# Five PSUM banks for cross attention, three for the experts, in a fixed-order decoder layer

**Profiler page.** One profiled execution on the slowest core, in us unless ns is written; L12 is line 12 of the kernel. 1 busy time (PEld: TensorE's weight loads), 2 busy tenths in 40 slices (PEclk: granted clock), 3 DMA queues, 4 the chain that ended last, 5 costly groups with the idle time before them and its releaser, 6 DMA issues. The chain is left out here.

```text
span 402.9 us, 9963 instructions; the slowest of 8 cores (400.3 to 402.9 us)
## 1 busy us (share of the span) xinstructions
PE 368.3 (91%) x3040; PEld 316.5 (79%) x3040; DVE 345.5 (86%) x1438; ACT 266.8 (66%) x872; POOL 210.8 (52%) x343
## 2 busy tenths in 40 slices
PE   1968899999999999999998898759998999999897
PEld 0957788788887989887896668537988897899796
DVE  4699998998999988989999775677998899898593
ACT  2663699846878577696699788554665765685141
POOL 0298468764677546479677880734063316206013
PEclk9979999999999999999999999967999999999999
DMA  7950300020002000000200102010001000000000
GB/s 184 311 153 0 81 1 2 3 78 2 2 2 80 2 2 2 2 2 2 40 30 2 28 0 105 26 39 12 3 26 29 26 22 18 27 2 2 27 2 26
DMA packets 10543, 14.11 MB, mean 35 GB/s; under 512 B 5020, under 2 KB 7932, under 8 KB 10364
## 3 DMA queue, kind: packets, MB, share of 16 engines
q1 hardware_dynamic: 10492, 13.49, 12.0%
HBM read 11.70 MB, written 1.05 MB: 32 GB/s over the span
## 5 line engine op out<-in xcount | busy, mean ns | idle before, releaser
L459 POOL TENSOR_TENSOR s_sm<-s_sm,s_rinv 128x512 f32<-128x512 f32 x64 | 67.6, 1079 | 28.4 <-DVE s_rinv L925 28.3
L622 ACT ACTIVATE s_sm<-s_sm,s_nm 128x256 f32<-128x256 f32 x128 | 63.8, 505 | 6.2 <-DVE s_nm L916 6.1
L916 DVE CUSTOM_DVE_ANT_0 s_sm<-s_ps,s_mb 128x256 f32<-128x256 f32 x128 | 48.1, 419 | 6.9 <-PE s_ps L957 3.2
L1535 ACT ACTIVATE w_raw<-w_raw,nmx 128x120 f32<-128x120 f32 x112 | 42.9, 386 | 8.7 <-DVE nmx L1764 7.7
L1908 PE MATMUL x_ps<-x_x2th,wh 128*128 128x256 f32 (+1 forms) x136 | 40.7, 300 | 1.6 <-DVE x_x2tl L1643 1.5
L636 ACT ACTIVATE s_pt<-s_ps 128x512 f32<-128x512 f32 x64 | 36.8, 594 | 5.9 <-PE s_ps L1136 5.6
L1136 PE MATMUL s_ps<-idn,s_sm 128*128 128x128 f32 x256 | 38.0, 278 | 1.1 <-ACT s_pt L636 1.1
L1477 POOL TENSOR_TENSOR x_hrl<-x_hf,x_hrh 128x256 fp32r<-128x256 f32 x32 | 22.9, 735 | 30.7 <-ACT x_hrh L1591 30.1
L1908 PE MATMUL x_ps<-x_x2tl,wh 128*128 128x256 f32 (+1 forms) x136 | 38.5, 283 | 0.0
L1908 PE MATMUL x_ps<-x_x2th,wl 128*128 128x256 f32 (+1 forms) x136 | 38.5, 283 | 0.0
L957 PE MATMUL s_ps<-s_pt,s_va 128*64 128x256 f32 x256 | 34.0, 390 | 1.3 <-DVE s_nm L916 0.7
(11 more groups left out here) (237 smaller groups left out, 1270.5 us busy)
## 6 DMA issues: line engine op xcount, KB each, us to landing
w_raw<-in_w SPq DMA_DIRECT2D x8, 385.0 KB, 5.0
s_sm<-in_w SPq DMA_DIRECT2D x2, 512.0 KB, 7.5
s_pt<-in_w SPq DMA_DIRECT2D x2, 512.0 KB, 7.7
w_raw<-in_w SPq DMA_DIRECT2D x1, 1024.0 KB, 6.5
s_pt<-in_w SPq DMA_DIRECT2D x2, 384.0 KB, 7.4
s_g1t<-in_w SPq DMA_DIRECT2D x2, 384.0 KB, 9.5
x<-in_x SPq DMA_DIRECT2D x1, 768.0 KB, 11.0
kbd<-front_r SPq DMA_DIRECT2D x48, 15.0 KB, 1.8
```

The costliest lines, as they stand in the source:

```text
L459: nc.gpsimd.tensor_tensor(two, two, rinv[:, u % DEEP, 2 * j:2 * j + 2].unsqueeze(2) .broadcast_to([P, 2, L]), ALU.mult).then_inc(pr_ready[ ...
L622: ins = nc.scalar.activation(sm[:, u % DEEP, h, :], sm[:, u % DEEP, h, :], ACT.Exp, bias=nm[:, u % DEEP, h:h + 1], scale=-1.0, accum_out=r ...
L916: ins = nc.vector.tensor_tensor_reduce(out=sm[:, u % DEEP, h, :], in0=fb.bank(s)[:, i * L:(i + 1) * L], in1=mb[:, t, :], scale=-SCALE, sca ...
L1535: ins = nc.scalar.activation(lm[:, t, h, :], lm[:, t, h, :], ACT.Exp, bias=nmx[:, t, h:h + 1], scale=-1.0, accum_out=sm[:, t, h:h + 1])
```

**Old kernel.**

| what | value |
|---|---|
| median of 3 runs | 404.93 us (404.4 to 439.12) |
| profiled execution: its time | 404.69 us |
| its span on the slowest core | 402.9 us (cores 400.3 to 402.9) |
| PE busy | 368.3 us, 91% |
| PEld busy | 316.5 us, 79% |
| DVE busy | 345.5 us, 86% |
| ACT busy | 266.8 us, 66% |
| POOL busy | 210.8 us, 52% |

**Task.**

```python
x = x + self_attention(layernorm(x))            # top-64 keys by an index score, 16 heads
n = layernorm(x)                                # 256 rows x 256 columns per sequence
q, k, v = heads16(n @ wq + bq), heads16(ctx @ wk + bk), heads16(ctx @ wv + bv)   # ctx: 120 rows
p = softmax(q @ k.T / 4 + (1 - mask) * -1e9) * gp
x = x + (p @ v) @ wo + bo
n = layernorm(x)
s = sigmoid(n @ gate_weight.T)                  # 8 experts, 4 groups: 2 groups, then 2 experts
w = normalised_top2(s + bias, s)
x = x + sum(w[e] * ((silu(n @ gate[e].T) * (n @ up[e].T)) @ down[e].T) for e in range(8))
```

**Modification.** The banks are divided anew, and the list has the same stages in another order, from the first to the last. Here the two places of the split and the first lines of each list, up to batch 0's first expert.

```diff
 CROSS_ORDER = ordered("""
-    c_e.0.2.0 c_re.0.0 c_p.0.0.0 c_p.0.0.1 c_ns.2.0 c_r.0.0 c_e.0.2.1 c_p.0.1.0 c_p.0.1.1 c_ns.2.1 c_kv.1 c_v.0
-    c_e.0.3.0 c_xb.0 c_ct.1 c_kb.1.0 c_re.0.1 c_p.0.2.0 c_p.0.2.1 c_e.0.3.1 c_p.0.3.0 c_r.0.1 w_down.0.0 c_rb.0.0
-    c_p.0.3.1 c_ol.0.0 c_ns.2.2 c_o.0.0 c_oh.0.0 c_ol.0.1 c_rb.0.1 c_oh.0.1 c_kb.1.1 c_ng.1 c_o.0.1 c_w.0 c_s.1.0.0
-    c_n2.0.0 c_n2.0.1 c_n2.0.2 w_down.0.1 w_down.0.2 c_n2.0.3 c_xb.1 c_ns.2.3 c_e.1.0.0 f_cp.0 c_n2.0.4 c_v.1
-    c_norm.2 c_s.1.0.1 c_n2.0.5 c_n2.0.6 c_n2.0.7 c_n2.0.8 c_re.1.0 c_e.1.0.1 c_n2.0.9 c_l.1.0.0 c_n2.0.10 c_s.1.1.0
-    c_l.1.0.1 c_n2.0.11 c_n2.0.12 c_n2.0.13 c_ct.2 c_s.1.1.1 c_x2.0 c_ns.2.4 c_p.1.0.0 c_p.1.0.1 c_e.1.1.0 c_e.1.1.1
-    w_down.0.3 c_p.1.1.0 c_x3.0 c_s.1.2.0 c_l.1.1.0 c_xn.2 c_r.1.0 c_p.1.1.1 c_s.1.2.1 f_gt.0 c_s.1.3.0 c_l.1.1.1
-    f_gu.0.0 f_g2.0 f_rt.0.0 f_rt.0.1 f_rt.0.2 f_rt.0.3 f_rt.0.4 c_s.1.3.1 c_e.1.2.0 f_gv.0.0 f_gu.0.1 c_rb.1.0
+    c_ns.2.0 c_p.0.0.0 c_ns.2.1 c_re.0.0 c_r.0.0 c_ng.1 c_p.0.0.1 c_e.0.2.0 c_ns.2.2 c_v.0 c_e.0.2.1 c_kv.1 c_kb.1.0
+    c_p.0.1.0 c_p.0.1.1 c_p.0.2.0 c_p.0.2.1 c_r.0.1 c_p.0.3.0 c_p.0.3.1 c_e.0.3.0 c_e.0.3.1 c_re.0.1 c_rb.0.0
+    c_ol.0.0 c_o.0.0 c_ol.0.1 c_xb.0 c_rb.0.1 c_ns.2.3 c_o.0.1 c_l.1.0.0 c_s.1.0.0 c_oh.0.0 c_w.0 c_s.1.0.1 c_n2.0.0
+    c_oh.0.1 w_down.0.0 c_n2.0.1 c_s.1.1.0 c_n2.0.2 c_n2.0.3 w_down.0.1 c_n2.0.4 c_s.1.1.1 c_n2.0.5 c_l.1.0.1
+    c_n2.0.6 c_n2.0.7 c_n2.0.8 c_ct.1 c_n2.0.9 w_down.0.2 c_n2.0.10 c_n2.0.11 c_e.1.0.0 c_n2.0.12 c_n2.0.13 c_x2.0
+    c_e.1.0.1 c_e.1.1.0 c_p.1.0.0 c_p.1.0.1 c_e.1.1.1 c_p.1.1.0 c_v.1 c_x3.0 c_ns.2.4 c_p.1.1.1 f_cp.0 c_s.1.2.0
+    c_kb.1.1 w_down.0.3 c_l.1.1.0 c_ns.3.0 c_s.1.2.1 f_rt.0.0 c_norm.2 f_rt.0.1 c_r.1.0 c_ct.2 f_gt.0 c_l.1.1.1
+    f_g2.0 c_e.1.2.0 f_rt.0.2 f_rt.0.3 c_s.1.3.0 c_e.1.2.1 c_s.1.3.1 f_gu.0.0 f_gv.0.0 c_re.1.0 f_rt.0.4 f_gu.0.1
...
 """)
...
-        ff = Fills(psb[0:4], full[0:4], free[0:4],
+        ff = Fills(psb[0:3], full[0:3], free[0:3],
                    [s for s in stages if s[0] in ("f_gt", "f_g2", "f_gu", "f_cb", "f_dn")])
-        fc = Fills(psb[4:8], full[4:8], free[4:8],
+        fc = Fills(psb[3:8], full[3:8], free[3:8],
                    [n for s in stages if s[0] in ("c_kv", "c_xt", "c_q", "c_l", "c_p", "c_rb", "c_o", "c_w", "c_x3")
                     for n in (logits(s) if s[0] == "c_l" else [s])])
```

More of the change, by code:

```diff
@@ L1190 @@
-    c_l.1.0.1 c_n2.0.11 c_n2.0.12 c_n2.0.13 c_ct.2 c_s.1.1.1 c_x2.0 c_ns.2.4 c_p.1.0.0 c_p.1.0.1 c_e.1.1.0 c_e.1.1.1
-    w_down.0.3 c_p.1.1.0 c_x3.0 c_s.1.2.0 c_l.1.1.0 c_xn.2 c_r.1.0 c_p.1.1.1 c_s.1.2.1 f_gt.0 c_s.1.3.0 c_l.1.1.1
-    f_gu.0.0 f_g2.0 f_rt.0.0 f_rt.0.1 f_rt.0.2 f_rt.0.3 f_rt.0.4 c_s.1.3.1 c_e.1.2.0 f_gv.0.0 f_gu.0.1 c_rb.1.0
-    c_o.1.0 c_e.1.2.1 c_p.1.2.0 f_rt.0.5 f_rt.0.6 f_gv.0.1 c_e.1.3.0 f_rt.0.7 f_rt.0.8 f_rt.0.9 f_rt.0.10 f_gu.0.2
-    f_rt.0.11 c_ol.1.0 f_rt.0.12 f_gu.0.3 f_gv.0.2 f_rt.0.13 c_p.1.2.1 c_e.1.3.1 f_rt.0.14 c_r.1.1 c_xt.2 f_gu.0.4
@@ L1195 @@
[L1195 to L1224, removed]
@@ L1225 @@
-    f_cb.3.0 f_h.3.4 f_gu.3.6 f_hh.3.2 f_cb.3.1 f_gv.3.6 f_cb.3.2 f_hh.3.3 f_hh.3.4 f_h.3.5 f_gu.3.7 f_cb.3.3
-    f_hh.3.5 f_h.3.6 f_hh.3.6 f_hh.3.7 f_gv.3.7 f_h.3.7 f_dn.3.0 f_dn.3.1
+    c_ns.2.0 c_p.0.0.0 c_ns.2.1 c_re.0.0 c_r.0.0 c_ng.1 c_p.0.0.1 c_e.0.2.0 c_ns.2.2 c_v.0 c_e.0.2.1 c_kv.1 c_kb.1.0
+    c_p.0.1.0 c_p.0.1.1 c_p.0.2.0 c_p.0.2.1 c_r.0.1 c_p.0.3.0 c_p.0.3.1 c_e.0.3.0 c_e.0.3.1 c_re.0.1 c_rb.0.0
+    c_ol.0.0 c_o.0.0 c_ol.0.1 c_xb.0 c_rb.0.1 c_ns.2.3 c_o.0.1 c_l.1.0.0 c_s.1.0.0 c_oh.0.0 c_w.0 c_s.1.0.1 c_n2.0.0
@@ new lines @@
+    f_rt.0.5 c_e.1.3.0 c_p.1.2.0 c_xb.1 f_rt.0.6 f_rt.0.7 f_rt.0.8 c_o.1.0 f_rt.0.9 f_rt.0.10 c_ol.1.0 c_rb.1.0
+    f_rt.0.11 f_gv.0.1 f_rt.0.12 f_rt.0.13 f_rt.0.14 c_xn.2 c_e.1.3.1 c_r.1.1 c_re.1.1 f_rt.0.15 f_gu.0.2 f_rt.0.16
+    c_p.1.2.1 c_oh.1.0 f_rt.0.17 f_rt.0.18 f_gu.0.3 c_kb.2.0 f_gv.0.2 f_rt.0.19 c_p.1.3.0 f_gv.0.3 c_p.1.3.1 f_h.0.0
+    f_gu.0.4 f_gv.0.4 c_kv.2 f_cb.0.0 f_h.0.1 c_xt.2 f_h.0.2 c_rb.1.1 c_ct.3 f_gu.0.5 c_ol.1.1 f_cb.0.1 c_ns.3.1
+    f_hh.0.0 c_o.1.1 f_gv.0.5 f_hh.0.1 c_oh.1.1 f_h.0.3 f_gu.0.6 f_gv.0.6 f_h.0.4 f_hh.0.2 c_q.2.0 f_h.0.5 f_cb.0.2
@@ new lines @@
+    f_hh.0.3 f_hh.0.4 f_gu.0.7 f_h.0.6 c_kb.2.1 f_gv.0.7 c_ng.2 f_cb.0.3 f_h.0.7 c_w.1 c_l.2.0.0 c_s.2.0.0 c_n2.1.0
+    c_s.2.0.1 c_n2.1.1 c_n2.1.2 c_ns.3.2 c_l.2.0.1 c_n2.1.3 c_s.2.1.0 f_hh.0.5 c_n2.1.4 f_dn.0.0 c_n2.1.5 f_hh.0.6
+    f_hh.0.7 c_ns.3.3 c_e.2.0.0 c_v.2 c_e.2.0.1 c_n2.1.6 c_n2.1.7 c_n2.1.8 c_n2.1.9 c_n2.1.10 c_n2.1.11 c_n2.1.12
+    c_norm.3 c_e.2.1.0 c_n2.1.13 c_x2.1 c_q.2.1 c_ns.3.4 c_s.2.1.1 f_dn.0.1 c_x3.1 c_p.2.0.0 c_p.2.0.1 c_re.2.0
+    c_s.2.2.0 c_e.2.1.1 c_l.2.1.0 c_xn.3 f_rt.1.0 c_p.2.1.0 f_gt.1 f_rt.1.1 f_rt.1.2 c_l.2.1.1 f_rt.1.3 f_rt.1.4
@@ new lines @@
+    f_rt.1.5 f_g2.1 f_rt.1.6 c_kv.3 c_r.2.0 c_s.2.2.1 c_kb.3.0 f_rt.1.7 f_gu.1.0 c_s.2.3.0 f_gu.1.1 f_gv.1.0
+    c_e.2.2.0 f_rt.1.8 f_rt.1.9 c_re.2.1 f_rt.1.10 f_gv.1.1 f_rt.1.11 f_gu.1.2 c_s.2.3.1 f_rt.1.12 f_rt.1.13
+    f_gv.1.2 c_xt.3 f_gu.1.3 c_e.2.2.1 f_rt.1.14 f_cp.1 c_p.2.1.1 f_gu.1.4 f_rt.1.15 f_rt.1.16 f_gv.1.3 c_e.2.3.0
+    f_rt.1.17 f_rt.1.18 f_rt.1.19 c_p.2.2.0 c_p.2.2.1 f_h.1.0 c_xb.2 f_gv.1.4 c_rb.2.0 c_r.2.1 f_gu.1.5 f_gv.1.5
+    f_h.1.1 c_e.2.3.1 c_ol.2.0 c_q.3.0 f_cb.1.0 f_hh.1.0 c_p.2.3.0 c_oh.2.0 c_ng.3 c_o.2.0 c_p.2.3.1 f_cb.1.1
@@ new lines @@
+    f_hh.1.1 f_gu.1.6 f_cb.1.2 f_h.1.2 f_gv.1.6 f_h.1.3 c_rb.2.1 f_hh.1.2 c_s.3.0.0 c_ol.2.1 f_hh.1.3 c_l.3.0.0
+    c_o.2.1 f_h.1.4 c_oh.2.1 c_s.3.0.1 c_s.3.1.0 f_hh.1.4 c_l.3.0.1 f_gu.1.7 f_h.1.5 f_h.1.6 f_cb.1.3 f_gv.1.7
+    c_kb.3.1 c_e.3.0.0 c_w.2 f_hh.1.5 c_n2.2.0 f_h.1.7 f_hh.1.6 c_n2.2.1 c_q.3.1 c_s.3.1.1 f_hh.1.7 c_n2.2.2
+    c_n2.2.3 c_n2.2.4 c_n2.2.5 c_n2.2.6 c_e.3.0.1 c_n2.2.7 c_n2.2.8 c_p.3.0.0 c_n2.2.9 c_n2.2.10 c_e.3.1.0 f_dn.1.0
+    c_n2.2.11 c_n2.2.12 c_n2.2.13 c_x2.2 f_dn.1.1 c_e.3.1.1 c_s.3.2.0 c_l.3.1.0 c_x3.2 c_r.3.0 c_p.3.0.1 c_s.3.2.1
@@ new lines @@
+    c_e.3.2.0 c_l.3.1.1 f_gt.2 c_s.3.3.0 c_s.3.3.1 f_rt.2.0 f_gu.2.0 f_rt.2.1 f_g2.2 f_cp.2 f_rt.2.2 c_re.3.0
+    f_gv.2.0 c_e.3.2.1 f_rt.2.3 f_rt.2.4 f_rt.2.5 c_p.3.1.0 c_v.3 f_gu.2.1 c_xb.3 f_rt.2.6 f_rt.2.7 c_p.3.1.1
+    f_rt.2.8 f_rt.2.9 f_gu.2.2 f_rt.2.10 f_rt.2.11 f_gv.2.1 c_p.3.2.0 f_rt.2.12 f_rt.2.13 c_e.3.3.0 c_re.3.1
+    f_gv.2.2 c_p.3.2.1 f_rt.2.14 f_rt.2.15 f_rt.2.16 f_gu.2.3 f_rt.2.17 c_rb.3.0 c_o.3.0 f_gu.2.4 f_rt.2.18
+    f_rt.2.19 f_gv.2.3 f_gv.2.4 c_e.3.3.1 c_p.3.3.0 f_h.2.0 c_r.3.1 f_gu.2.5 c_oh.3.0 c_ol.3.0 f_cb.2.0 f_gv.2.5
@@ new lines @@
+    c_p.3.3.1 f_h.2.1 f_h.2.2 f_gu.2.6 f_gv.2.6 f_hh.2.0 c_ol.3.1 f_cb.2.1 c_rb.3.1 f_hh.2.1 f_h.2.3 f_h.2.4
+    f_hh.2.2 c_o.3.1 c_oh.3.1 f_h.2.5 f_hh.2.3 f_cb.2.2 f_gu.2.7 f_cb.2.3 f_h.2.6 f_gv.2.7 f_h.2.7 c_w.3 c_n2.3.0
+    c_n2.3.1 c_n2.3.2 c_n2.3.3 c_n2.3.4 c_n2.3.5 c_n2.3.6 c_n2.3.7 f_hh.2.4 c_n2.3.8 f_hh.2.5 c_n2.3.9 f_hh.2.6
+    f_dn.2.0 c_n2.3.10 c_n2.3.11 c_n2.3.12 c_n2.3.13 f_hh.2.7 c_x2.3 f_dn.2.1 c_x3.3 f_gt.3 f_rt.3.0 f_gu.3.0 f_g2.3
+    f_rt.3.1 f_gv.3.0 f_rt.3.2 f_rt.3.3 f_rt.3.4 f_gu.3.1 f_rt.3.5 f_gv.3.1 f_rt.3.6 f_rt.3.7 f_rt.3.8 f_rt.3.9
@@ L1227 @@
+    f_gu.3.2 f_rt.3.10 f_gv.3.2 f_rt.3.11 f_gu.3.3 f_rt.3.12 f_gv.3.3 f_rt.3.13 f_rt.3.14 f_rt.3.15 f_gu.3.4
+    f_rt.3.16 f_rt.3.17 f_gv.3.4 f_cp.3 f_rt.3.18 f_rt.3.19 f_gu.3.5 f_gv.3.5 f_h.3.0 f_h.3.1 f_h.3.2 f_h.3.3
+    f_h.3.4 f_hh.3.0 f_cb.3.0 f_cb.3.1 f_hh.3.1 f_gu.3.6 f_hh.3.2 f_hh.3.3 f_cb.3.2 f_hh.3.4 f_gv.3.6 f_h.3.5
+    f_gu.3.7 f_h.3.6 f_cb.3.3 f_gv.3.7 f_hh.3.5 f_hh.3.6 f_h.3.7 f_dn.3.0 f_hh.3.7 f_dn.3.1
 """)
```

**Predicted.** The prediction took TensorE to bound the cross part. From 404.9 us it took 2.2 us for the moved logits and scores and added 0.2 us for the experts' third bank: 402.9 us, range 397.0 to 407.0.

**Outcome.** About level: a run takes 0.37% more time than it did.

The changed kernel took 407.1 us in the median of 11 runs (405.31 to 448.24), beside 404.97 us for the kernel before in 11 runs. In four of its eleven runs some cores had a lower granted clock (0.80 to 0.92, the others 0.97 to 0.98); the comparison leaves such runs out, and the median of the other seven is 406.26 us. The ratio is 1.0037, with a 95% interval of 1.0023 to 1.0052: a little slower, about 1.5 us, where 2.0 us less had been predicted. The median of all runs lies just above the upper end of the range, 407.0 us.

What follows compares the result with a forecast made beforehand.

Steps and rivals of the forecast that it cites:

- TensorE bounds the cross part: Cross part, 240 to 403 us: TensorE busy 148.75 of 163 us, so an order can directly win only 14.3 us of waits.
- The low clock between 260 and 280 us: Batch 0's output projection and normalisation: 5.3 us hang on the clock, expected to stay low; otherwise time near 398 us.
- The step that failed first: Batch 1's first logits go before batch 0's output projection: 1.35 us fall into the wait for the projection's input.
- The second half of that step: Batch 1's softmax scores go before the norm's steps: about 0.9 us leave VectorE's path ahead of the third transpose.
- The experts' third bank: Experts' fills: a 1.2 us hold should be covered by two more fills on TensorE; 0.2 us new waits at the end.
- The rival in the prediction: Gate-and-up fills: 32 each wait one more VectorE operation, 13 us, ending at 418 us; slower by over 2% given 0.07.

**Why the prediction was wrong.**

The main cause of the outcome, shown by undoing it: in two places the changed kernel gave back more than it won elsewhere. One is batch 1's first logits, set in front of batch 0's output projection, where TensorE waits 2.8 us for the DMA of their keys and then takes 1.5 us of logits, although the projection's own input was ready 1.0 us before the keys landed. The other is the last batch's experts, whose stretch grew from 24.6 to 25.4 us: the old order with three PSUM banks takes 28.3 us there, and the new order, which three banks can bear, brings the router's weights later. With the new order and a fourth bank for that batch the stretch stayed at 25.4 us, with the old order and a fourth bank it was 24.6 us. With the logits put back, and with the old order and a fourth bank for the last batch, the kernel took 404.17 us beside 405.98 us for the change timed with it, a ratio of 0.9973 to the kernel before.

- The prediction held that TensorE bounds the cross part and that little can be won there. TensorE is still busy 147.8 of the last 163.5 us, and the best kernel measured gains 0.27%. (The cross part's first transposes stand at 249.3 us, not near 255 us as the prediction had it.) That the whole effect stayed under 0.6% is in part luck: dividing the banks five to three under the old list cost 6.4 us, and the new list gave most of it back, where the prediction had 0.2 us for the one and nothing for the other. The low clock between 260 and 280 us was expected to stay, and it did (0.70 and 0.61 before, 0.83 and 0.66 after, on the profiled cores).
- The step that failed first: the prediction let 1.35 us of logits fall into the 1.8 us in which TensorE waits for the projection's input. It took for granted that the logits' own input was there. In the changed kernel the eight DMA issues for the key blocks begin at 254.77 us and the last lands some 7 us later, at 261.8 us. The projection began 2.6 us later instead. With the logits put back behind the projection the kernel took 404.57 us, a ratio of 0.9983, where the changed kernel had 1.0037 and, measured once more, 1.0018. The trace of the kernel before could have told it. Its eight issues (start us, us) and the median time from such an issue to its landing, 1.8 us, are:

```profile
255.25 6.19 SPq L1383 DMA_DIRECT2D kbd<-front_r  x8
...
kbd<-front_r SPq DMA_DIRECT2D x15, 15.0 KB, 1.8
```

The eighth issue, 0.6 us long, begins at about 260.85 us, so the keys are there at about 262.7 us, while the gap for the logits lay from 258.6 to 260.35 us.

- The second half of that step, 0.9 us of scores off VectorE's path, was half right. The third transpose of the probabilities did come about 1.1 us earlier in the cross part. But the next work on TensorE is the transpose of the norm, and the norm hangs on the projection: TensorE waited 1.4 us for it, and the transpose of the norm came as late as before (273.26 - 249.72 = 23.5 us into the cross part, before 272.77 - 249.30 = 23.5 us). With the logits put back it came at 22.5 us.
- The experts' third bank was priced at 0.2 us of new waits at the end, and the last stretch grew by 0.8 us. The prediction counted a bank's hold as tanh and two VectorE operations with nothing in between, 1.2 us. In the kernel before the second expert's fill of the last batch starts on TensorE and ends its drain on VectorE in these rows:

```profile
381.48 0.39 PE L1908 MATMUL x_ps<-x_x2th,wh 128*128 128x256 f32 x1
...
386.90 0.41 DVE L1865 TENSOR_TENSOR w_raw<-x_ps,x_gs 128x256 f32<-128x256 f32 x1
```

That is 5.8 us, since VectorE takes router steps and other experts' work from its list in between. At 1.42 us of matmuls a fill, 5.8 us are about four banks. So three banks under the old list cost 3.7 us in the last stretch and 6.4 us in all (411.84 us with the division alone). The new list drains that fill 3.3 us after its start, which puts the router's last step 11.3 instead of 10.4 us behind the norm's drain, and TensorE waits 0.7 us for that.

- The rival in the prediction, a VectorE operation of 0.41 us more for each of the 32 fills, 13 us in all, had the right place and the wrong rule. With the banks divided and the old list kept, TensorE waited for such drains three times in the last stretch, 3.1 us in all: the wait is not per fill, it comes where the list puts a drain late.

The Trainium skill says under "DMA: Bandwidth & Descriptors", in its rules for kernel authors, to issue a DMA early, compute, and wait for its semaphore late, so that its fixed cost is overlapped. The runs agree: with the logits put back, so that the projection stands between the key DMAs and the logits, TensorE has no wait for these keys; with the logits first it waits 2.8 us.

What stays open: where the new list and the fifth attention bank win. From the first to the fourth drain of a transposed norm the changed kernel took 102.9 and 103.0 us in two profiles, before 103.6 us; and up to the first such drain, with the logits put back, 23.9 us in two profiles, before 24.7 us. No run separates list and bank, and the spread between cores is larger.

**What to carry to other kernels.**

Before work is moved into another's wait, look in the old trace for the moment at which its own inputs land; the last of a row of DMA issues counts, not the first, and on an engine that takes its list in order the ready work behind a wait pays for it too. How many PSUM banks a group needs is read from the time between a fill's first matmul and its drain in the stretch, router steps and all, divided by the matmul time of one fill: 5.8 us by 1.42 us asked for about four, an estimate that ignores the smaller fills between. When a change has one part that costs and one that repays, time the parts: here the division cost 6.4 us alone and the list repaid all but 1.5 us of it (0.7 us in the second measurement).

**What the runs showed of the hardware that was not expected.**

Cores of one execution run the same program at different times through the sparse stretch: in the profile of the kernel before the cross part began between 247.9 and 250.1 us. Four cores had a mean granted clock of 0.83 over 255 to 285 us and four 0.77. The first four took 152.1 to 152.2 us for the cross part, the others 153.5 to 153.7 us: 1.4 us between them, as large as the whole effect measured here, and the slowest core sets the time.

```profile
255.00:285.00 30.00, 23.25 (x180) 17.20 (x178) 23.61 (x129) 17.27 (x74) 12.50 (x26) 0.83 0.10 22
...
255.00:285.00 30.00, 23.08 (x160) 16.73 (x161) 22.13 (x119) 16.34 (x69) 12.75 (x27) 0.77 0.09 22
```

These are cores 0 and 1 of the kernel before (stretch, length, busy us of PE, PEld, DVE, ACT and POOL, clock, DMA share, GB/s). The clock over that stretch is not the whole of it: in the profile of the changed kernel all eight cores had 0.83 and took 152.1 to 153.8 us. A single profile can so hide or feign a difference of this size; the changed kernel's first profiled execution, 405.31 us, was the fastest of its eleven runs.
